# A graph layer and eight experts on one core: a drain inside GpSimd's last pass, and SP waiting for the last scatters

## The chip, the core and the metric

The kernel runs on one core of a Trainium2 chip (trn2). The metric is the device time of one execution in microseconds, the median of several runs, lower being better. The engines are TensorE (PE), VectorE (DVE), ScalarE (ACT), GpSimd (POOL) and SP, which here only sends DMAs.

## The reference

`x` is 2048 rows of 512, `adj` a 2048 x 2048 matrix. The first half adds a quantised graph layer, the second a mixture of eight experts with one expert for each row:

```python
support = relu(quant(layernorm(x)) @ quant(weight))
x = x + adj @ quant(support)                      # with the scaling factors
t = layernorm(x)
probs = softmax(t @ gate_w); e = argmax(probs)    # at most 640 rows for an expert
x = x + probs[e] * (relu(t @ w1[e]) @ w2[e])      # w1: 512 x 2048, w2: 2048 x 512
```

## The kernel before

Every engine's program is written out by hand in one block, with semaphores between them. TensorE first makes the support rows and then `adj @ support` by row tiles of 128; each finished tile of `x` goes out to HBM, to `out` and, normalised, to `xn_rows` (GpSimd sends both, 16 plain DMAs each). The choice of an expert and the place in its list are worked out while the last tiles run, and become a table of row numbers, `slot_idx`.

Then comes one pass for each expert (and for each second half of an expert with more than 320 rows). Here that is n_pass = 8 passes. A pass takes up to 320 rows in three segments of 128, 128 and 64 (`NSEG` = 3). TensorE multiplies them by `w1` and `w2` in split precision; SP loads the weights, 64 transfers of 1 MB. ScalarE and VectorE split the weights and copy the results.

GpSimd's part in the passes is indirect DMAs, each by one column of 128 (or 64) row numbers. `gather(p)` fetches the normalised rows of a later pass from `xn_rows` (3 DMAs). `residual(p)` copies the row numbers into `idx_s`, fetches the rows of `out` that the pass will add to (3 DMAs into `xres`, part of `fb`) and the rows' probabilities (3 DMAs into `p_s`). `scatter(done, c)` waits for `fin_ready[c]`, which VectorE raises when it has `xres + p_s * y` of segment c in place (L1006), and writes the rows to `out` (L431). The results of a pass are turned and summed during the next pass, so the scatters of the last pass stand behind the loop, at the very end.

The loop of GpSimd over p = 1 to n_pass - 1 (L444) does three scatters, waits until they have landed, then `residual(p)` and, if there is a further pass, `gather(p + 2)`. Behind the loop come the three scatters of the last pass and three waits on `scattered[c]`, with `wait_apart`: a wait and an increment of a counter that nothing waits for (L72 and L73 hold its two instructions). The DMAs of GpSimd raise their semaphore by 16 when their data has landed.

When an engine's program ends, the block (L77 is where the profile puts it) has each engine execute a DRAIN, and then a barrier of all engines ends the kernel. SP's program ends after a read of the number of passes (L332) and an `If` for passes beyond the eighth, which isn't taken here. The program opens (L1410) with a drain and a barrier of the same form.

Of the kernel before, what the change touches and what calls it, by code (L numbers as in the profile page):

```python
# [14 lines left out]
NSEG = len(SLOT_TILES)  # L15
# [53 lines left out]
def wait_apart(engine, sem, value, tick):  # L69


    engine.wait_ge(sem, value)  # L72
    engine.sem_inc(tick, 1)  # L73


def gnn_moe_kernel(nc, x_in, adj_in, w_in, scal_in, gate_in, experts_in, out, xn_rows, prob_rows):
    with ExitStack() as ctx:  # L77
# [6 lines left out]
        def sem(name):  # L84
            return ctx.enter_context(nc.semaphore(name))
# [114 lines left out]
        pool_tick = sem("pool_tick")  # L200
        vec_tick = sem("vec_tick")
        pe_tick = sem("pe_tick")
        scal_ready = sem("scal_ready")
        need_ready = sem("need_ready")
        w_stat_ready = sem("w_stat_ready")
# [50 lines left out]
        scattered = [sem(f"scattered{c}") for c in range(NSEG)]  # L256
# [29 lines left out]
        def _(sp):  # L286
# [33 lines left out]
            def load_pass(p, e):  # L320
                for i in range(2 * NC):
                    load_item(p, e, i, freed(p, i))
# [10 lines left out]
            with sp.If(n_pass > E):  # L333
                with sp.Fori(E, n_pass) as p:
                    e = sp.value_load(tab_i[0:1, 0, bass.ds(p, 1)], min_val=0, max_val=E - 1)
                    load_pass(p, e)

        @block.gpsimd
        def _(pool):
            ch = Chain(pool, pool_s)  # L340
# [59 lines left out]
            n_pass = pool.value_load(tab_i[0:1, 3, 0:1], min_val=E, max_val=E + MAX_OVER)  # L400

            def gather(p):

                col = pool.value_load(tab_i[0:1, 1, bass.ds(p, 1)], min_val=0, max_val=COLS - NSEG)
                wait_apart(pool, xt_full, NSEG * p, pool_tick)
                nc.gpsimd.tensor_copy(idx_g[:], slot_idx[:, bass.ds(col, NSEG)]).then_inc(staged, 1)
                wait_apart(pool, staged, p, pool_tick)
                for c, n in enumerate(SLOT_TILES):
                    gather_dma(c, n, idx_g)

            def residual(p):

                col = pool.value_load(tab_i[0:1, 1, bass.ds(p, 1)], min_val=0, max_val=COLS - NSEG)
                nc.gpsimd.tensor_copy(idx_s[:], slot_idx[:, bass.ds(col, NSEG)]).then_inc(picked, 1)
                wait_apart(pool, picked, p + 1, pool_tick)
                for c, n in enumerate(SLOT_TILES):
                    nc.gpsimd.indirect_dma_start(
                        out=xres[0:n, c, :], out_offset=None, in_=out[:, :],
                        in_offset=bass.IndirectOffsetOnAxis(ap=idx_s[0:n, c:c + 1], axis=0),
                        bounds_check=T - 1, oob_is_err=False).then_inc(x1_in[c], 16)  # L420
                for c, n in enumerate(SLOT_TILES):
                    nc.gpsimd.indirect_dma_start(
                        out=p_s[0:n, c:c + 1], out_offset=None, in_=prob_rows[:, :],
                        in_offset=bass.IndirectOffsetOnAxis(ap=idx_s[0:n, c:c + 1], axis=0),
                        bounds_check=T - 1, oob_is_err=False).then_inc(x1_in[c], 16)

            def scatter(done, c):

                n = SLOT_TILES[c]
                wait_apart(pool, fin_ready[c], done + FIN_0[c], pool_tick)  # L430
                nc.gpsimd.indirect_dma_start(  # L431
                    out=out[:, :], out_offset=bass.IndirectOffsetOnAxis(ap=idx_s[0:n, c:c + 1], axis=0),
                    in_=xres[0:n, c, :], in_offset=None,
                    bounds_check=T - 1, oob_is_err=False).then_inc(scattered[c], 16)
# [9 lines left out]
            with pool.Fori(1, n_pass) as p:  # L444
                for c in range(NSEG):
                    scatter(p, c)
                for c in range(NSEG):
                    wait_apart(pool, scattered[c], 16 * p, pool_tick)
                residual(p)
                with pool.If(p + 1 < n_pass):  # L450
                    gather(p + 2)
                    pool.nop()
            for c in range(NSEG):
                scatter(n_pass, c)
            for c in range(NSEG):
                wait_apart(pool, scattered[c], 16 * n_pass, pool_tick)

        @block.scalar
        def _(act):
# [959 lines left out]
```

## Time and profile before

| | us |
|---|---|
| median of 3 runs | 668.8 (668.13 to 671.25) |
| the profiled execution | 668.8 |
| its span in the profile | 667.2 |
| TensorE busy | 598.7 |
| VectorE busy | 412.1 |
| ScalarE busy | 296.9 |
| GpSimd busy | 136.8 |

The span runs from the first to the last instruction of the program; the 1.6 us between it and the execution's time lie around it. Times in the rows are counted from the start of the span. An instruction shown with the engine's name and a q (POOLq, SPq) is one of that engine's sequencer, which takes waits, register work, branches and drains, and hands the rest to the engine; these don't count as busy.

### The profile page before, as it was taken

Reading aid. Unit: us, or ns where it says so; the run is one execution under the profiler, and the core shown is the slowest. Engines: PE = TensorE matmul, PEld = TensorE weight load, DVE = VectorE, ACT = ScalarE, POOL = GpSimd, SP = SyncE. Lnnn points to the kernel's source line nnn. Section 1 sums busy time; section 2 is a strip of 40 time slices with the busy share of each in tenths; the row PEclk is TensorE's granted clock in tenths of the full one; section 3 lists DMA queues with packets and bytes.
Section 4 is the critical chain, followed back from the end, with each engine's and each line's share of the span. In section 5 each row is a group of like instructions: output and inputs, shape, how many; then the busy total and the mean of one; then the engine's idle time right before and its main releaser. Section 6 shows DMA issues by size and latency. Waiting matters only on the chain.

```text
span 667.2 us, 13600 instructions
## 1 busy us (share of the span) xinstructions
PE 598.7 (90%) x4240; PEld 556.4 (83%) x4241; DVE 412.1 (62%) x866; ACT 296.9 (44%) x577; POOL 136.8 (21%) x186
## 2 busy tenths in 40 slices
PE   1799999999972899999999999999999999999991
PEld 1578778888861899999999999999999999999980
DVE  7997685666864456666665666666556666665631
ACT  1788353333211345545444544544445454544420
POOL 3100121111014402001600610520331150060041
PEclk9999989999995899999999999999999999999996
DMA  8504484554112434533653465455453464364011
GB/s 322 247 1 190 152 321 174 189 187 177 62 64 60 157 126 172 229 151 138 241 210 140 172 231 200 155 178 204 191 181 157 167 252 172 142 235 177 26 36 36
DMA packets 21399, 110.45 MB, mean 166 GB/s; under 512 B 5101, under 2 KB 5117, under 8 KB 10752
## 3 DMA queue, kind: packets, MB, share of 16 engines
q1 hardware_dynamic: 12816, 89.15, 35.1%
q0 software_dynamic: 8560, 21.01, 9.0%
q8 instruction: 12, 0.20, 0.1%
q14 instruction: 11, 0.09, 0.0%
HBM read 100.30 MB, written 13.64 MB: 171 GB/s over the span
## 4 chain that ended last, share of the span: by engine, by line
PE 84%; DVE 6%; issue 5%; ACT 2%; DMA 1%; POOL 0%; SPq 0%; DVEq 0%; POOLq 0%; ACTq 0%
PE row_acc L1279 30%; PE y_acc L1290 29%; PE row_acc L1143 13%; PE y_acc L1090 2%; PE y_acc L1137 2%; PE tp L1269 2%; PE tp L1261 2%; PE row_acc L1080 2%; ACT hi L466 1%; DMA x<-x_rows 1%; DVE bn L679 1%; PE tp L1127 1%; DVE lo L625 1%; PE tp L1101 1%; DMA fb<-xn_rows,slot_idx 1%
## 5 line engine op out<-in xcount | busy, mean ns | idle before, releaser
L1279 PE MATMUL row_acc<-S,hi 128*128 x1024 | 200.5, 292 | 21.3 <-issue 21.3
L1290 PE MATMUL y_acc<-fr,hi 128*128 128x256 f32 (+3 forms) x1024 | 196.4, 288 | 0.0
L1279 PEld LDWEIGHTS row_acc<-S,hi 128*128 128x128 f32 x1024 | 162.4, 191 | 28.7 <-issue 28.7
L793 DVE TENSOR_TENSOR lo<-raw,hi 128x512 fp32r<-128x512 f32 x256 | 165.4, 688 | 2.6
L1290 PEld LDWEIGHTS y_acc<-fr,hi 128*128 128x128 f32 x1024 | 161.0, 190 | 0.0
L1279 PE MATMUL row_acc<-S,lo 128*128 x512 | 147.7, 288 | 0.0
L1290 PE MATMUL y_acc<-fr,lo 128*128 128x256 f32 (+3 forms) x512 | 147.2, 287 | 0.0
L523 ACT ACTIVATE hi<-raw 128x512 fp32r<-128x512 f32 x256 | 146.3, 622 | 0.0
L1046 DVE SCALAR_TENSOR_TENSOR fr<-row_acc,fr 128x320 fp32r<-128x320 f32 x128 | 62.7, 490 | 128.9 <-ACT fr L602 128.9
L602 ACT ACTIVATE fr<-row_acc 128x320 fp32r<-128x320 f32 x128 | 56.0, 438 | 165.7 <-PE row_acc L1279 165.0
L1279 PEld LDWEIGHTS row_acc<-S,lo 128*128 128x128 f32 x512 | 97.8, 191 | 0.0
L1290 PEld LDWEIGHTS y_acc<-fr,lo 128*128 128x128 f32 x512 | 97.2, 190 | 0.0
L1143 PE MATMUL row_acc<-S,hi 128*128 128x512 f32 x208 | 85.1, 409 | 0.0
L1143 PE MATMUL row_acc<-S,lo 128*128 128x512 f32 x208 | 82.2, 395 | 0.0
L431 POOL DMA_INDIRECT out_rows<-fb,idx_s x24 | 23.7, 987 | 258.8 <-DVE fb L1006 258.2
L625 DVE SCALAR_TENSOR_TENSOR lo<-raw,con,hi 128x512 fp32r<-128x512 f32 x64 | 44.6, 744 | 6.4 <-ACT hi L466 6.2
L1143 PEld LDWEIGHTS row_acc<-S,hi 128*128 128x128 f32 x208 | 39.7, 191 | 7.8
L1143 PEld LDWEIGHTS row_acc<-S,lo 128*128 128x128 f32 x208 | 39.7, 191 | 7.7
L466 ACT ACTIVATE hi<-raw,con 128x512 fp32r<-128x512 f32 x64 | 42.0, 711 | 5.6 <-PE y_acc L1090 5.5
L570 ACT ACTIVATE S<-tp 128x512 f32 (+3 forms) x27 | 14.2, 526 | 63.1 <-PE tp L1261 63.1
L993 DVE TENSOR_TENSOR S<-tp,S 128x512 f32 (+3 forms) x27 | 16.3, 603 | 30.7 <-ACT S L570 30.7
L385 POOL DMA_DIRECT2D out_rows<-fb x16 | 8.9, 557 | 124.6 <-DVE fb L777 67.7
(194 smaller groups left out, 538.2 us busy)
## 6 DMA issues: line engine op xcount, KB each, us to landing
raw<-experts SPq DMA_DIRECT2D x64, 1024.0 KB, 6.2
raw<-adj_tiles SPq DMA_DIRECT2D x16, 1024.0 KB, 5.3
out_rows<-fb POOLq DMA_DIRECT2D x16, 256.0 KB, 2.4
xn_rows<-x POOLq DMA_DIRECT2D x16, 256.0 KB, 2.3
x<-x_rows SPq DMA_DIRECT2D x3, 1024.0 KB, 10.3
fb<-gnn_weight SPq DMA_DIRECT2D x2, 512.0 KB, 4.7
x<-x_rows SPq DMA_DIRECT2D x2, 512.0 KB, 6.7
fb<-xn_rows,idx_g POOLq DMA_INDIRECT x24, 6.1
```

The source lines that it names most:

```text
L431: nc.gpsimd.indirect_dma_start(out=out[:, :], out_offset=bass.IndirectOffsetOnAxis(ap=idx_s[0:n, c:c + 1], axis=0), in_=xres[0:n, c, :], i ...
L466: nc.scalar.activation(piece(hi, slot, j), piece(raw, slot, j), ACT.Copy if scale is None else ACT.Identity, scale=1.0 if scale is None el ...
L523: nc.scalar.activation(piece(hi, slot, j), piece(raw, item % RING, j), ACT.Copy).then_inc(hi_ready, 1)
L570: nc.scalar.activation(dst, tp[(c + 1) % 2][:, 0:KD * n].rearrange("p (k n) -> p k n", k=KD), ACT.Copy) \
L602: nc.scalar.activation(h_hi[:, s % 2, :], row_acc[s % 2][:, 0:HALF], ACT.Relu) \
L625: v.scalar_tensor_tensor(out=piece(lo, slot, j), in0=a, scalar=scale, in1=b, op0=ALU.mult, op1=ALU.subtract).then_inc(lo_ready, 1)
L793: v.tensor_tensor(piece(lo, slot, j), piece(raw, item % RING, j), piece(hi, slot, j).bitcast(F32), ALU.subtract).then_inc(lo_ready, 1)
L993: v.tensor_tensor(x_lo, tp[(c + 1) % 2][:, 0:KD * n].rearrange("p (k n) -> p k n", k=KD), x_hi.bitcast(F32), ALU.subtract).then_inc(xt_lo, 1)
L1046: v.scalar_tensor_tensor(out=h_lo[:, s % 2, :], in0=row_acc[s % 2][:, 0:HALF], scalar=0.0, in1=h_hi[:, s % 2, :].bitcast(F32), op0=ALU.max ...
L1143: last = mm(row_acc[j % 2][:], part[:, j, jt * P:(jt + 1) * P], S[:, jt, :], start=(jt == 0 and part is hi), stop=(jt == NT - 1 and part i ...
L1279: last = mm(row_acc[i % 2][:, 0:w], a[:, 0, at:at + P], b(k, w), start=(k == 0 and m == 0), stop=(k == KD - 1 and m == 2))
L1290: last = mm(y_acc[k][:, 0:w], a[:, 1, at:at + P], b[:, i % 2, 0:w], start=False, stop=False, skip_group_check=True)
```

## The change

GpSimd gets one `drain` behind its loop over the passes, ahead of the three last scatters. The three waits for the landing of these scatters are taken off GpSimd and put at the end of SP's program, with a counter `sync_tick` of their own. Everything else is the same.

```diff
--- before.py
+++ after.py
@@ -200,6 +200,7 @@
         pool_tick = sem("pool_tick")
         vec_tick = sem("vec_tick")
         pe_tick = sem("pe_tick")
+        sync_tick = sem("sync_tick")
         scal_ready = sem("scal_ready")
         need_ready = sem("need_ready")
         w_stat_ready = sem("w_stat_ready")
@@ -335,6 +336,9 @@
                     e = sp.value_load(tab_i[0:1, 0, bass.ds(p, 1)], min_val=0, max_val=E - 1)
                     load_pass(p, e)
 
+            for c in range(NSEG):
+                wait_apart(sp, scattered[c], 16 * n_pass, sync_tick)
+
         @block.gpsimd
         def _(pool):
             ch = Chain(pool, pool_s)
@@ -450,10 +454,9 @@
                 with pool.If(p + 1 < n_pass):
                     gather(p + 2)
                     pool.nop()
+            nc.gpsimd.drain()
             for c in range(NSEG):
                 scatter(n_pass, c)
-            for c in range(NSEG):
-                wait_apart(pool, scattered[c], 16 * n_pass, pool_tick)
 
         @block.scalar
         def _(act):
```

## Rows read from the trace of the kernel before

**Rows 1.** The page: busy time, and the chain that ended last, by engine.

```profile
PE 598.7 (90%) x4240; PEld 556.4 (83%) x4241; DVE 412.1 (62%) x866; ACT 296.9 (44%) x577; POOL 136.8 (21%) x186
...
PE 84%; DVE 6%; issue 5%; ACT 2%; DMA 1%; POOL 0%; SPq 0%; DVEq 0%; POOLq 0%; ACTq 0%
```

**Rows 2.** The chain of waits, from 648 us: start us, us, what.

```profile
651.35 0.76 DVE fb L1006
...
655.67 0.92 POOL out_rows L431
```

**Rows 3.** Windows of the end: busy us (instructions) by engine, clock, DMA share, GB/s.

```profile
657.00:658.00 1.00, 0.00 (x0) 0.00 (x0) 0.00 (x0) 0.00 (x0) 0.00 (x0) 0.50 0.30 72
658.00:659.00 1.00, 0.00 (x0) 0.00 (x0) 0.00 (x0) 0.00 (x0) 0.00 (x0) 0.50 0.00 0
...
665.00:667.20 2.20, 0.00 (x0) 0.00 (x0) 0.00 (x0) 0.00 (x0) 0.00 (x0) 0.50 0.00 0
```

**Rows 4.** Instructions of L77, the block's end: ns min/median/max, start us.

```profile
L77 POOLq EVENT_SEMAPHORE  x2: 17/17/17, 667.0 to 667.1; - x2
L77 SPq DRAIN  x1: 7/7/7, 613.3 to 613.3; - x1
L77 ACTq DRAIN  x1: 792/792/792, 649.4 to 649.4; - x1
L77 PEldq DRAIN  x1: 702/702/702, 652.2 to 652.2; - x1
L77 DVEq DRAIN  x1: 784/784/784, 652.9 to 652.9; - x1
L77 POOLq DRAIN  x1: 8815/8815/8815, 658.1 to 658.1; - x1
```

**Rows 5.** Instructions of L73, GpSimd's, from the same kind of view.

```profile
L73 POOLq EVENT_SEMAPHORE  x104: 17/17/17, 75.7 to 658.1; - x104
```

**Rows 6.** Instructions of L1410, the program's opening, from the same kind of view.

```profile
L1410 POOLq DRAIN  x1: 168/168/168, 0.5 to 0.5; - x1
```

**Rows 7.** Timeline of GpSimd, first microsecond: start us, us, what.

```profile
0.56 0.10 POOL L1410 MEMSET const-uint8-127<- 128x1 uint8 x1
```

**Rows 8.** The view of DMA issues, GpSimd's: count, KB each, us to landing.

```profile
out_rows<-fb POOLq DMA_DIRECT2D x16, 256.0 KB, 2.4
xn_rows<-x POOLq DMA_DIRECT2D x16, 256.0 KB, 2.3
...
fb<-xn_rows,idx_g POOLq DMA_INDIRECT x24, 6.1
fb<-out_rows,idx_s POOLq DMA_INDIRECT x24
p_s<-prob_rows,idx_s POOLq DMA_INDIRECT x24
out_rows<-fb,idx_s POOLq DMA_INDIRECT x24, 2.7
fb<-xn_rows,slot_idx POOLq DMA_INDIRECT x3, 2.9
...
prob_rows<-probT POOLq DMA_DIRECT2D x1, 8.0 KB, 2.8
```

**Rows 9.** Instructions of L444, GpSimd's loop over the passes.

```profile
L444 POOLq COMPARE_BRANCH  x7: 40/50/58, 328.8 to 645.0; - x7
```

**Rows 10.** Timeline of GpSimd from 640 us: start us, us, what, idle before.

```profile
648.14 0.95 POOL L422 DMA_INDIRECT p_s<-prob_rows,idx_s  x1 [0.30 <-issue]
653.02 1.04 POOL L431 DMA_INDIRECT out_rows<-fb,idx_s  x1 [3.93 <-DVE fb L1006]
```

**Rows 11.** Timeline of ScalarE from 645 us.

```profile
649.42 0.77 ACT L577 ACTIVATE fb<-y_acc 128x320 f32<-128x320 f32 x2 [2.87 <-PE y_acc L1290]
```

**Rows 12.** Windows of the last gathers' landing, columns as in rows 3.

```profile
649.50:650.00 0.50, 0.00 (x0) 0.00 (x0) 0.50 (x2) 0.50 (x2) 0.00 (x0) 1.00 0.04 1
```

## The prediction

> **What bounds the kernel now.** I read the page first, then the chain of waits, then the engines by short windows of the last stretch, and last the instructions at the line where all engines leave the program. The page says that TensorE is busy for 90% of the span and that 84% of the chain that ended last is TensorE [rows 1]. The change leaves TensorE's, VectorE's and ScalarE's programs alone, so it can only move the part after their last work. The chain of waits gives that part: VectorE's first final sum ends at 652.11, GpSimd then sends the three last scatters, and the chain ends with the third at 655.67 + 0.92 = 656.59 us, 10.6 us ahead of the end of the span [rows 2]. The windows say what those 10.6 us hold: packets until about 658, then nothing on any engine and no DMA at all for 9 us [rows 3]. The list of instructions at the leaving line names it. GpSimd's DRAIN starts at 658.1 and takes 8815 ns, the barrier's semaphore events follow at 667.0 to 667.1 [rows 4]. The other four engines' drains there take 7 to 792 ns, and have ended by 653.7. So the end of the kernel is: last scatter sent, its data landed (GpSimd's last semaphore event of the scatter waits is at 658.1 [rows 5]), 8.8 us of drain, 0.25 us of barrier.
>
> **What the 8.8 us are.** The same instruction appears once more on GpSimd, at 0.5 us, where no DMA had been sent: 168 ns, ending under 0.1 us behind the engine's last memset (0.56 + 0.10 = 0.66) [rows 6, 7]. When the late one starts, the scatters have landed and GpSimd has been idle for 1.5 us. So its 8.8 us are neither a fixed price of any drain nor a wait for data. What differs is that GpSimd has sent DMAs: 24 + 24 + 24 + 24 indirect ones, 3 with slot_idx, 16 + 16 + 1 plain ones, 132 in all [rows 8]. The nearest reading is a bookkeeping that costs something for each DMA since the last drain, 8815 / 132 = 67 ns each. The other reading, a fixed price once any DMA was sent, is the rival on the slower side below.
>
> The Trainium skill, in "VectorE: DVE Perf Modes", section "The DRAIN you can't avoid", puts the drains of a program's frame at about 12 ns on all five engines; by it neither drain would count and the sum would be the moved waits alone, no change. The trace disagrees: 8815 ns, and the row decides.
>
> **The change part by part.**
>
> *The drain ahead of the last scatters.* GpSimd's sequencer runs ahead of its cores: it passes the loop's last branch at 645.0 [rows 9], so it reaches the new drain there. Its cores are still writing descriptors for the last residual gathers, the third p_s gather from 648.14 to 649.09, and they idle from then to 653.02, 3.9 us, the only cover [rows 10]. When the bookkeeping can begin is not shown for GpSimd with work in flight. The nearest rows are the memset drain above and ScalarE's at the leaving line: it starts at 649.4, takes 0.79, and ends within 0.05 us of ScalarE's last copy at 649.42 + 0.77 [rows 4, 11]. These drains sit until their engine is quiet. I take it that the bookkeeping starts at 649.1, and keep 645.0 as the other bound. The data of those gathers have landed about 1 us later (the window from 649.5 has the last packets [rows 12], and with a landing's own time I put it at 650.1), which lies under the bookkeeping if it goes in order of issue; at worst the start is 650.1.
>
> Length: 129 of the 132 DMAs are behind it, 129 x 0.067 = 8.6 us. It ends at 649.1 + 8.6 = 657.7.
>
> *What is queued behind it.* The three scatters, in order. VectorE's sums are all done by 653.6, so the waits on fin_ready cost nothing by then. From a release to the start of a scatter the trace has 0.91 us (652.11 to 653.02) [rows 2, 10]; with the register operation and the event that now also stand behind the drain, 1.0. The first scatter starts at 658.7 where it was 653.0, 5.7 us late. That is the price of the edit: 8.6 us of work against 3.9 us of cover, and 1.0 us of dispatch that had lain under VectorE's work. The three go out back to back as they did (3.57 us from the first start to the last end) and the third ends at 662.3. Nobody but the end of the kernel waits for them.
>
> *The final drain.* It keeps 3 DMAs, 0.2 us, and has to see the last landing: 658.1 - 656.6 = 1.5 us behind the third scatter, so 663.8. Bounds for what it keeps: under 0.1 us behind the landing (the memset drain) and the full 8.8 us. I take 0.1.
>
> *The waits on SP.* SP left its program at 613.3 [rows 4], its n_pass load is earlier work that it does already. It now stays for three waits and three semaphore increments, of 17 ns each by GpSimd's row of them [rows 5]; they are satisfied with the landing that the end waits for anyway. Behind them stands only SP's own drain of 7 ns, and who waits for that is the barrier. Cost 0 to 0.1 us, inside the 0.1 above; if GpSimd's final drain were long, SP would be hidden altogether. What the move takes off GpSimd: its final drain may be reached before the landing, at 662.3 instead of 663.8, worth something only if that drain is still long. No DMA is sent from SP here, and none is moved past its queue; the loads of weights have all been issued.
>
> *Sum.* 663.8 + 0.1 + 0.25 of barrier = 664.15 against 667.2: 3.05 us saved. In parts: the final drain 8.8 to 0.1, and 5.7 given back. The profiled run took 668.8 us with a span of 667.2, and the median of the runs is also 668.8, so the forecast is 668.8 - 3.05 = 665.7 us.
>
> **Rivals.**
>
> A, *the forecast*: bookkeeping for each DMA, cleared by a drain, begun when the cores are quiet. 665.7. If it begins only when the gathers have landed (650.1), 1.0 later: 666.7 (A2). For it: the two drains that end just behind their engine's last work.
>
> B, *bookkeeping overlaps*: the sequencer works through its list from 645.0 on, while the cores still write descriptors. 645.0 + 8.6 = 653.6, first scatter at 654.6, 1.6 late; saved 8.8 - 0.1 - 1.6 = 7.1, so 661.7. For it: the sequencer is free from 645.0 and most of the list is long landed; against it the rows of the other drains. The Trainium skill, in "PSUM — Partial Sum Buffer", section "Engine vs sequencer instructions", has it that a drain waits for the engine to go fully idle; by that B falls, and ScalarE's 0.79 us agree.
>
> C, *slower*: once DMAs have been sent a drain costs 8.8 us each time, or it doesn't clear the list. The first ends at 649.1 + 8.8 = 657.9, the scatters end at 662.5, and the second, now begun at 662.5 since the waits are SP's, ends at 671.3; span 671.5, time 673.1. For it: nothing in the trace shows two drains with DMAs ahead of both, and the early one at 0.5 us had none. Against it: nothing needs 8.8 us when all is landed, unless it is a count. The sign turns where the final drain keeps more than 0.1 + 3.05 = 3.1 of its 8.8 us. If in C the first began at 645.0 it would be 668.8 + 0.3: no change (C2).
>
> D, *the drain does not do what it says*: it returns at once in the middle of the program and the final one stays 8.8 us; only the moved waits count, 658.1 to 656.6, 1.5 us at best: 667.3 to 668.8.
>
> **How the numbers follow.** A 0.47, A2 0.10, B 0.22, C 0.12, C2 0.03, D 0.06. The likeliest is A, 665.7. A and A2 with B and their terms' bounds (0.5 us for the walk and dispatch below B, 1 us above A2) give 661.0 to 667.9, which holds some 0.8; C, C2 and a part of D are left out. About 0.5%, 3.3 us, is what a measurement of this kernel can tell from no change, so the line for faster is 665.5, next to the forecast: of A I count 0.42 as faster, all of B, a little of A2, 0.44 in all. Same: the rest of A and A2, C2 and D, 0.43. Slower: C, with a margin, 0.13.
>
> **What would show it.** In the profile after: a second long DRAIN on GpSimd, of 8.6 us of its own behind the last p_s gather (record from 645.0 to about 657.7 in A, to 653.6 in B), the first scatter at 658.7 (A) or 654.6 (B), and the DRAIN at the leaving line ending within 0.2 us of the last landing (A, B) or taking 8.8 us again (C, D). The forecast is wrong if bookkeeping goes by something other than the number of DMAs, if it begins before the cores are quiet, or if the final drain does not shrink.

## The result, and the profile after

The changed kernel takes 664.93 us, median of 20 runs, against 668.05 us for the kernel before in the same comparison: a ratio of 0.9953, 95% interval 0.9940 to 0.9966, or 3.1 us less. The forecast had 3.05 us less; its 665.7 us stood on the 668.8 of the first three runs, where the 20 runs of the kernel before have 668.05. The profiled execution took 665.54 us with a span of 663.9.

The view of the instructions at the block's end (ns min/median/max, first and last start in us), which answers to [rows 4]:

```profile
L77 POOLq EVENT_SEMAPHORE  x2: 17/17/17, 663.7 to 663.8; - x2
L77 ACTq DRAIN  x1: 792/792/792, 649.2 to 649.2; - x1
L77 PEldq DRAIN  x1: 702/702/702, 652.0 to 652.0; - x1
L77 DVEq DRAIN  x1: 780/780/780, 652.7 to 652.7; - x1
L77 POOLq DRAIN  x1: 4056/4056/4056, 659.6 to 659.6; - x1
L77 SPq DRAIN  x1: 7/7/7, 663.6 to 663.6; - x1
```

GpSimd's last drain now ends at 659.65 + 4.06 = 663.7, as soon as it may: the first part of its record is time in which the last two scatters were still to be written and landed. The other drains are what they were. The new drain, in the same view:

```profile
L457 POOLq DRAIN  x1: 12565/12565/12565, 644.9 to 644.9; - x1
```

and the waits, GpSimd's and now SP's, which answer to [rows 5]; SP's last starts at 663.6, when the last scatter has landed:

```profile
L73 POOLq EVENT_SEMAPHORE  x101: 17/17/17, 75.5 to 659.0; - x101
...
L73 SPq EVENT_SEMAPHORE  x3: 17/17/17, 661.3 to 663.6; - x3
```

GpSimd's timeline, which answers to [rows 10]:

```profile
647.96 0.96 POOL L426 DMA_INDIRECT p_s<-prob_rows,idx_s  x1 [0.30 <-issue]
658.51 1.04 POOL L435 DMA_INDIRECT out_rows<-fb,idx_s  x1 [9.59 <-issue]
659.86 0.99 POOL L435 DMA_INDIRECT out_rows<-fb,idx_s  x1 [0.30 <-issue]
661.16 0.93 POOL L435 DMA_INDIRECT out_rows<-fb,idx_s  x1 [0.31 <-issue]
```

The third p_s gather ends at 648.92. The first scatter starts at 658.51, 9.59 us later, where it was 3.93. Its wait is no longer put down to VectorE but to "issue", because what holds it is the drain on GpSimd's own sequencer. The chain of waits has the same stretch:

```profile
644.94 1.42 POOLq L457
...
647.96 0.96 POOL p_s L426
648.92 8.61 issue
...
661.16 0.93 POOL out_rows L435
```

The record of the drain starts at 644.94 and lasts 12.57 us, so it ends at 657.50, 8.58 us behind the cores' last work. The windows (columns as in [rows 3]) show an idle stretch as before, but ahead of the scatters and not behind them:

```profile
655.00:660.00 5.00, 0.00 (x0) 0.00 (x0) 0.00 (x0) 0.00 (x0) 1.19 (x2) 0.51 0.00 0
660.00:661.00 1.00, 0.00 (x0) 0.00 (x0) 0.00 (x0) 0.00 (x0) 0.85 (x1) 0.50 0.68 262
...
663.00:663.90 0.90, 0.00 (x0) 0.00 (x0) 0.00 (x0) 0.00 (x0) 0.00 (x0) 0.50 0.01 0
```

From the end of the third p_s gather to the end of the span the kernel before needs 667.2 - 649.1 = 18.1 us, this one 663.9 - 648.9 = 15.0. That difference is the whole 3.1 us.

### The profile page after: what moved, and what is told of

Same layout as the page of the kernel before. It is cut to its first block, busy times and chain, and to the rows that moved or that the text cites. A ratio compares the mean times of both kernels' runs of the same rounds, so it can differ in the third digit from the quotient of the medians.

```text
span 663.9 us, 13601 instructions
## 1 busy us (share of the span) xinstructions
PE 597.0 (90%) x4240; PEld 555.6 (84%) x4241; DVE 412.0 (62%) x866; ACT 296.8 (45%) x577; POOL 135.4 (20%) x186
## 4 chain that ended last, share of the span: by engine, by line
PE 79%; DVE 7%; issue 7%; ACT 3%; DMA 1%; POOL 1%; POOLq 1%; DVEq 0%; SPq 0%; ACTq 0%
PE row_acc L1282 30%; PE y_acc L1293 28%; PE row_acc L1146 11%; PE y_acc L1093 2%; PE y_acc L1140 2%; PE tp L1264 2%; PE tp L1272 2%; ACT hi L469 1%; DVE bn L682 1%; PE row_acc L1083 1%; PE tp L1130 1%; DVE lo L628 1%; DMA fb<-gnn_weight 1%; DVE fb L742 1%; PE tp L1104 1%
## 6 DMA issues: line engine op xcount, KB each, us to landing
x<-x_rows SPq DMA_DIRECT2D x3, 1024.0 KB, 10.4
```

## The experiments

The table has the kernels that were timed against the kernel before in repeated runs. "Tail" is the span less the end of the third p_s gather. It leaves out the work ahead, whose end lies between 647.2 and 650.8 in these profiled runs without any change to it. In the versions marked with a star the gather ends some 0.6 us nearer to VectorE's sums, for a reason that no edit explains: the first scatter starts 3.3 us behind it, where the kernel before has 3.9. The next column is free of this. It is the span less the start of VectorE's first final sum, which releases the first scatter wherever no drain holds it up.

| kernel | ratio to before (95% interval) | tail, us | end behind VectorE's first final sum, us | final drain behind the last scatter's end, us |
|---|---|---|---|---|
| before | 1 | 18.1 | 15.8 | 1.5 wait, then 8.8 |
| the change | 0.9953 (0.9940 to 0.9966) | 15.0 | 12.8 | 1.6 |
| drain only | 0.9969 (0.9955 to 0.9983) | 15.2 | 13.0 | 1.5 wait, then 0.3 |
| waits only | 0.9985 (0.9971 to 0.9999) | 16.5 | 14.3 | 8.8 |
| drain before the loop* | 0.9938 (0.9923 to 0.9954) | 14.1 | 12.4 | 6.9 |
| drain in each pass* | 0.9872 (0.9849 to 0.9896) | 9.1 | 7.5 | 2.0 |
| in each pass and behind the loop | 0.9887 (0.9866 to 0.9909) | 9.3 | 7.1 | 1.6 |
| no GpSimd drain at the end* | 0.9855 (0.9838 to 0.9872) | 8.8 | 7.1 | none |
| thirty more DMAs* | 0.9977 (0.9959 to 0.9996) | 16.7 | 15.2 | 1.5 wait, then 7.8 |
| drain after six DMAs* | 1.0027 (1.0014 to 1.0039) | 19.1 | 17.4 | 1.5 wait, then 10.4 |

A time difference in microseconds below is the ratio's distance from 1, times the time of the kernel before. The waits for the last scatters stand on SP, as in the change, in "waits only", "drain before the loop" and the three versions behind it in the table; in "drain only" and in the two last ones they stay on GpSimd. "List" is used below for whatever the drain works through; the runs show only what it costs.

### The two parts alone

The first two runs take the change apart. The theory was the forecast's: the drain costs so much for each DMA since the last one. The rival was that the gain comes from the moved waits.

```diff
+            nc.gpsimd.drain()
             for c in range(NSEG):
                 scatter(n_pass, c)
```

> Only the early drain; the waits for the last scatters stay on GpSimd. Theory (a drain costs 67 ns for each GpSimd DMA since the last drain, and starts when GpSimd's cores are quiet): the early drain ends 8.6 us behind the last p_s gather, the scatters are 5.5 us late, the final drain starts 0.1 us behind the last landing and keeps 3 DMAs, 0.2 to 0.3 us. Time 3.0 us under the kernel before, 0.1 to 0.3 over the full change. Rival (the gain came from the moved waits): no gain or slower, since the early drain then only delays.

```profile
L77 POOLq EVENT_SEMAPHORE  x2: 17/17/17, 663.2 to 663.3; - x2
...
L77 POOLq DRAIN  x1: 294/294/294, 662.9 to 662.9; - x1
```

The final drain takes 294 ns with three DMAs behind it, all landed. The time is 2.1 us under the kernel before (0.9969), the tail 0.2 us over the full change. The gain is for the most part the drain's; once the final drain is short, the moved waits bring only 0.2 us of tail, as expected. The 3.0 us of the expectation lies at the edge of the interval, the tail's 2.9 us is nearer.

```diff
-            for c in range(NSEG):
-                wait_apart(pool, scattered[c], 16 * n_pass, pool_tick)
...
+            for c in range(NSEG):
+                wait_apart(sp, scattered[c], 16 * n_pass, sync_tick)
```

> Only the moved waits; no early drain. Theory: GpSimd reaches the final drain before its last scatter is written, the count of 132 DMAs starts at the end of the last scatter (656.6) and runs beside the landing: it ends 8.8 us behind the last scatter instead of 1.5 + 8.8, so 1.5 us under the kernel before. Rival (the drain first waits for the last landing, then counts): no change, within 0.1 us.

The third scatter and the drain at the block's end:

```profile
657.09 0.93 POOL L435 DMA_INDIRECT out_rows<-fb,idx_s  x1 [0.30 <-issue]
```

```profile
L77 POOLq DRAIN  x1: 11190/11190/11190, 655.7 to 655.7; - x1
```

The scatter ends at 658.02 and the drain at 666.85: 8.82 us, with the landing under it. Before it was 1.5 us and then 8.8. The ratio 0.9985 is 1.0 us, the end behind VectorE's first sum is 1.5 us nearer, as expected. So the drain doesn't first wait for the last landing and then count; it waits for the cores and begins.

### The drain where GpSimd idles for longer

If a drain clears the list, it belongs where the idle time is long enough to hold it. The diff is against the changed kernel.

```diff
             with pool.Fori(1, n_pass) as p:
+                nc.gpsimd.drain()
                 for c in range(NSEG):
                     scatter(p, c)
...
-            nc.gpsimd.drain()
             for c in range(NSEG):
                 scatter(n_pass, c)
```

> The drain stands at the head of each of the seven passes of GpSimd's loop, ahead of its scatters, where GpSimd idles some 14 us; none behind the loop; waits on SP. Theory: the first drain (48 DMAs behind it) takes 3.2 us of its own, the next six (12 DMAs each) 0.8 us, all hidden; the final one has 12 DMAs (3 scatters, 6 residual gathers, 3 last scatters), 0.8 us under the landing of 1.5 us. The last scatters start on time, the span ends 0.4 us behind the last landing, 8.6 us under the kernel before (some 660.0). Rival (fixed price once DMAs were sent): 8.8 us for every drain, the final one too, 1.5 us under before at best.

The time falls by 8.6 us (0.9872), almost the whole of the old drain, and the rival of a fixed price is gone. The drains inside the loop, the one at the end, and SP's waits:

```profile
L449 POOLq DRAIN  x7: 7242/8889/9463, 261.0 to 593.7; - x7
```

```profile
L77 POOLq DRAIN  x1: 4335/4335/4335, 652.6 to 652.6; - x1
```

```profile
L73 SPq EVENT_SEMAPHORE  x3: 17/17/17, 654.2 to 656.4; - x3
```

Two things came out otherwise than expected. The drains in the loop are long, 7.2 to 9.5 us of record: they stand behind the gathers for a later pass, whose data need a median of 6.5 us to land in this run, and the drain waits for them. It is hidden in six of the seven passes. In the first pass the gather's writing ends at 263.8, the drain at 261.0 + 7.2 = 268.3, and the scatter comes at 286.3, when VectorE releases it:

```profile
262.67 1.11 POOL L380 DMA_INDIRECT fb<-xn_rows,idx_g  x1 [0.30 <-issue]
286.25 1.04 POOL L435 DMA_INDIRECT out_rows<-fb,idx_s  x1 [22.47 <-DVE fb L1009]
...
552.35 1.05 POOL L435 DMA_INDIRECT out_rows<-fb,idx_s  x1 [7.78 <-issue]
```

In the sixth pass (the last line) it isn't. The idle stretch ahead of the first scatter is 22.4 us in the first pass of the kernel before, but only 7.0 to 9.8 us in the six others, not some 14, and 7.0 in this one. The drain ends at 551.34 and the scatter starts 7.8 us behind the gather, 0.8 us late. The next scatter waits for VectorE again, so this delay doesn't reach the end.

And the final one, with 12 DMAs, ends at 652.62 + 4.34 = 656.95, 0.54 us behind the last landing by the semaphore's record, although the work for 12, 1.0 us at the price found below, had 1.4 us between the cores' last work and that landing. With 3 DMAs, in the change, that distance is 0.17 us. So a part of the price, (0.54 - 0.17) / 9 = 41 ns for each DMA, comes only when everything has landed. The first drain in the loop, with 48 DMAs, agrees: the last gather has landed at 266.26 by its semaphore, the drain ends 2.02 us behind it, and 48 x 41 ns are 1.97 us.

The same with one more drain behind the loop:

```diff
             with pool.Fori(1, n_pass) as p:
+                nc.gpsimd.drain()
...
             nc.gpsimd.drain()
             for c in range(NSEG):
                 scatter(n_pass, c)
```

> The drain at the head of each pass and once more behind the loop; waits on SP. Theory: the one behind the loop has 9 DMAs whose data land at about 650.3 and ends 0.4 us behind that, under the cover that lasts to 652; the scatters are on time; the final drain has 3 DMAs and ends 0.17 us behind the last landing where the version with the drain in the loop alone had 0.54. Time 660.0, the same as that version within what can be measured; in the trace the end lies 0.4 us nearer to the last landing. Rival (every drain costs some us more): the scatters are late, 1 us or more slower than that version.

```profile
L458 POOLq DRAIN  x1: 6293/6293/6293, 642.5 to 642.5; - x1
```

```profile
L77 POOLq DRAIN  x1: 3959/3959/3959, 652.4 to 652.4; - x1
```

The drain behind the loop, with 9 DMAs, ends at 642.55 + 6.29 = 648.84, 1.6 us behind the last p_s gather and well inside the cover of 3.9. The scatters are on time. The final one ends 0.16 us behind the landing. The difference to the version before it can't be seen in the times (0.9887 and 0.9872, intervals that overlap); in the trace the end lies 7.1 us behind VectorE's first sum, where it was 7.5.

Then the suspected cost alone, taken away. The program's block can be closed without a drain of GpSimd; SP still waits for the scatters, and the early drain is left out too, so the comparison is with "waits only".

```diff
-        block = ctx.enter_context(nc.Block())
+        block = ctx.enter_context(nc.Block(no_gpsimd_drain=True))
```

> The block is closed without GpSimd's drain; the waits for the last scatters are on SP as in the change, and there is no early drain. Theory (the drain alone is what stands between the last landing and the barrier): the span ends 0.3 us behind the last landing, 658.4, 8.8 us under the kernel before, 660.0 in time. Rival (something else of that length ends there, such as a reset of the DMA queues): the end stays where it is.

```profile
L77 SPq EVENT_SEMAPHORE  x2: 17/17/17, 657.8 to 657.9; - x2
L77 POOLq EVENT_SEMAPHORE  x2: 17/17/17, 657.8 to 657.9; - x2
...
L77 SPq DRAIN  x1: 7/7/7, 657.7 to 657.7; - x1
```

Nothing else of that length stands there: SP's drain is at 657.7, the barrier's events at 657.8, the end at 658.0. The ratio is 0.9855 (9.7 us), a little over the 8.8 expected; the end behind VectorE's first sum goes from 15.85 to 7.08 us, which are the 8.8. Its ratio is the lowest of all, but its interval overlaps those of both versions with a drain in each pass, and the trace puts it level with the second of them. Whether anything else needs this drain, no run here shows.

### What the price goes by

The forecast had 8815 ns / 132 = 67 ns for each DMA. Thirty tiny ones were to show it.

```diff
             gather(1)
             pool.wait_ge(prob_set, 1)
+            for i in range(30):
+                pool.dma_start(tiny[:, i:i + 1], scal_in[0:1, 0:1]).then_inc(tiny_in, 16)
+            pool.wait_ge(tiny_in, 16 * 30)
```

> The kernel before with 30 more GpSimd DMAs of 4 bytes each in GpSimd's idle time ahead of the first residual gathers, waited for there; nothing else reads them. Theory (price for each DMA): the final drain has 162 DMAs, 8.8 + 2.0 = 10.8 us, and the kernel is 2.0 us slower. Rival (price by the descriptors or bytes that were sent): 30 transfers of one row against some 17000 rows add under 0.1 us, the drain stays 8.8. Rival (fixed price): the drain stays 8.8.

```profile
L77 POOLq DRAIN  x1: 7753/7753/7753, 656.9 to 656.9; - x1
```

All three theories missed. The final drain got shorter, 7.75 us with 162 DMAs, 1.06 us under the kernel before, and the kernel 1.5 us faster (0.9977). Neither the count nor the bytes can give less for more. So the list must lose entries somewhere, and the price for each must be found where it doesn't. Two kernels that only measure put drains behind known numbers of DMAs, all landed, into a buffer (`spare`, the later `xres`) that nothing reads before it is filled anew:

```diff
+            for n in (10, 20, 40, 80, 120, 160):
+                for i in range(n):
+                    pool.dma_start(spare[0:1, i:i + 1], scal_in[0:1, 0:1]).then_inc(tiny_in, 16)
+                n_tiny += n
+                wait_apart(pool, tiny_in, 16 * n_tiny, pool_tick)
+                nc.gpsimd.drain()
+            for n in (10, 40, 80, 120):
+                for i in range(n):
+                    pool.dma_start(spare[:, 12 * i:12 * i + 12], xn_rows[0:P, 0:12]).then_inc(rows_in, 16)
+                n_rows += n
+                wait_apart(pool, rows_in, 16 * n_rows, pool_tick)
+                nc.gpsimd.drain()
             residual(0)
```

> A kernel that measures only: the kernel before with eleven drains in GpSimd's program ahead of the first residual gathers, each with all earlier DMAs landed. Behind the first are 39 DMAs; behind the others 10, 20, 40, 80, 120, 160 transfers of 4 bytes, then 10, 40, 80, 120 transfers of 128 rows of 48 bytes, all into an unused buffer. The whole gets some 400 us longer. Theory (77 ns for each DMA, whatever its size): 3.05, then 0.8, 1.6, 3.1, 6.2, then less than 77 ns for each at 120 and 160; the transfers of 128 rows the same 0.8, 3.1, 6.2. Rival (price by descriptors, 16 times as many for 128 rows or more): the small ones cost a fraction of this, the ones of 128 rows the full price.

The instructions of the two lines, one drain at a time: after 10, 80, 120 and 160 tiny transfers, then after 10, 80 and 120 of 128 rows.

```profile
L454 POOLq DRAIN  x1: 859/859/859, 229.4 to 229.4; - x1
...
L454 POOLq DRAIN  x1: 6571/6571/6571, 317.4 to 317.4; - x1
...
L454 POOLq DRAIN  x1: 9837/9837/9837, 385.5 to 385.5; - x1
...
L454 POOLq DRAIN  x1: 2651/2651/2651, 479.5 to 479.5; - x1
...
L460 POOLq DRAIN  x1: 859/859/859, 489.5 to 489.5; - x1
...
L460 POOLq DRAIN  x1: 6576/6576/6576, 562.2 to 562.2; - x1
...
L460 POOLq DRAIN  x1: 609/609/609, 638.4 to 638.4; - x1
```

Between 10 and 120 tiny transfers the drain grows by (9837 - 859) / 110 = 81.6 ns for each, and 0.04 us are left at zero. The transfers of 128 rows cost the same, 859 and 6576 ns for 10 and 80: the price goes by the DMA, not by rows or bytes. It holds for the kernel's own indirect DMAs too. Behind the last drain of the series GpSimd sends 93 DMAs, all of them indirect, and the drain at the block's end costs 7653 ns, where 93 x 81.6 + 40 are 7629:

```profile
L77 POOLq DRAIN  x1: 7653/7653/7653, 1028.0 to 1028.0; - x1
```

In the series, at 160 tiny ones the drain costs what 32 would, at 120 large ones what 7 would. The breaks were then looked for, with 126, 127, 128, 129 and 132 tiny transfers and 112, 113, 114, 116 and 127 of 128 rows in place of the numbers above:

> A kernel that measures only, made as the series before: behind its drains, all earlier DMAs landed, are 39 DMAs, then 126, 127, 128, 129 and 132 transfers of 4 bytes, then 112, 113, 114, 116 and 127 transfers of 128 rows of 48 bytes. Theory (the list is emptied at the 128th DMA, and at the 114th where each has 128 rows, as 160 left 32 and 120 left 7): small ones 10.3, 10.4, then about 0, 0.1 and 0.4 us; those of 128 rows 9.2, 9.3, then about 0.1, 0.2 and 1.1 us. Rival (the two short drains of the first series came from time that had passed, or the place in a ring that a drain doesn't reset): no break between 127 and 128, or one at another count.

After 128, 129 and 132 tiny transfers, then after 113, 114 and 127 large ones:

```profile
L454 POOLq DRAIN  x1: 10491/10491/10491, 436.4 to 436.4; - x1
...
L454 POOLq DRAIN  x1: 119/119/119, 515.3 to 515.3; - x1
...
L454 POOLq DRAIN  x1: 371/371/371, 585.4 to 585.4; - x1
...
L460 POOLq DRAIN  x1: 9266/9266/9266, 719.7 to 719.7; - x1
...
L460 POOLq DRAIN  x1: 124/124/124, 794.9 to 794.9; - x1
...
L460 POOLq DRAIN  x1: 1186/1186/1186, 935.6 to 935.6; - x1
```

128 cost 10.49 us and 129 cost 0.12; 113 large ones cost 9.27 us and 114 cost 0.12. The list is emptied when the 129th tiny or the 114th large transfer comes, and counts on from there (132 leave 4, 127 leave 14). The expectation had the first break one too low. In the kernel itself the drop is partial. At 81.6 ns, 8815 ns are 107.5 DMAs of 132, and in the change 8.58 us are 104.7 of 129, if its work starts when the cores are quiet. These two lengths differ by 2.8 DMAs where the lists differ by 3, which bears that start out.

One drain before GpSimd's loop leaves 84, below any break. There is none behind the loop:

```diff
+            nc.gpsimd.drain()
             with pool.Fori(1, n_pass) as p:
```

> One drain ahead of GpSimd's loop over the passes, none behind it; waits on SP. 48 DMAs are behind it, 84 are left for the final drain. The first four runs left this: a drain takes about 0.05 us plus 77 ns for each DMA since the last one, of which some 41 ns only come once all have landed, and 132 DMAs cost as little as 113 would. Theory (linear up to some number between 48 and 129, then less): the final drain takes 84 x 0.077 + 0.05 = 6.5 us behind the last scatter, the end of the span lies 6.8 us behind the last scatter instead of 10.6, 3.8 us under the kernel before. Rival (a drain with most landed costs some fixed amount near 8): 1.5 us under at best, and 10 us if the final drain keeps little.

```profile
655.56 0.93 POOL L435 DMA_INDIRECT out_rows<-fb,idx_s  x1 [0.30 <-issue]
```

```profile
L77 POOLq DRAIN  x1: 9289/9289/9289, 654.1 to 654.1; - x1
```

The last scatter ends at 656.49, the drain at 663.42: 6.93 us, and 84 x 0.0816 + 0.04 = 6.89. (The expectation's 6.5 used 77 ns; the series wasn't measured yet.) The time fell by 4.1 us where 3.8 was expected; by the trace the end is 3.4 us nearer to VectorE's first sum, which is 1.5 + 8.8 - 6.9.

And the sharpest test: a drain that leaves a few DMAs fewer than the break makes the end longer. The second kernel has `j == 0` in place of `j == 2`.

```diff
-            with pool.Fori(0, NT // RING) as g:
+            for j in range(RING):
+                rows_dma(j, j)
+                if j == 2:
+                    nc.gpsimd.drain()
+            with pool.Fori(1, NT // RING) as g:
```

> The kernel before with one drain after GpSimd's first six DMAs, far ahead of the end; the waits on GpSimd as before. 126 DMAs are left for the final drain. The series gave 82 ns for each DMA up to 120 behind a drain, and far less at 160. Theory (82 ns each up to about 127, and something is dropped from the list when it reaches 128): 126 x 0.082 + 0.04 = 10.4 us of final drain, against 8.8 with 132: the kernel gets 1.6 us slower by one drain more and six DMAs fewer in the list. Rival (the list loses entries for another reason, at another place): 8.8 less 6 x 0.08, 8.3 us, 0.5 us under the kernel before.

```profile
L77 POOLq DRAIN  x1: 10363/10363/10363, 659.3 to 659.3; - x1
```

> The same with the drain after the first two DMAs: 130 are left for the final one. Theory (list loses entries at 128): about the 8.6 to 8.8 us of 129 and 132 DMAs, less than the kernel with 126. Rival: 8.6, more than the kernel with 126.

```profile
L77 POOLq DRAIN  x1: 8815/8815/8815, 656.6 to 656.6; - x1
```

126 DMAs left: 10.36 us, with 10.4 expected, and the kernel is 1.8 us slower (1.0027, interval above 1; 1.5 us by the trace). 130 left: 8.815 us, to the nanosecond what 132 cost before, and the end lies as far behind VectorE's first sum (15.8 us) as there. This version ran once, but its edit differs from the other only in the place of the drain, so the loss isn't that of the loop's unrolled first round. An added drain at the wrong place is a loss. The number that is lost differs, 22.5 of 130 here and 24.5 of 132 before, but what is left is the same 107.5. In this kernel, in the kernel before and in the change (24.3 of 129) it is as if what GpSimd sent up to about its 25th DMA were gone from the list.

## Why the prediction was right

**What the end consists of.** Shown: with the drain taken away the end lies 0.4 us behind the last landing.

**The start of the early drain.** The prediction took 649.1, when the cores are quiet, and not 645.0 (B) or the landing at 650.1 (A2). The record from 644.94 to 657.50 lasts 12.57 us, of which 8.58 lie behind the cores' last work; B would have ended it at 653.5. "Waits only" says the same of the final drain, 8.82 us from the last scatter's end with the landing inside, where the same 132 DMAs cost 8.815 us with all landed. The rule of the Trainium skill, "PSUM — Partial Sum Buffer", section "Engine vs sequencer instructions", that a drain waits until the engine is idle, agrees with these rows. The figure of about 12 ns, in the Trainium skill, "VectorE: DVE Perf Modes", section "The DRAIN you can't avoid", is for the drains of the preamble and postamble. GpSimd's drains inside the program and at the block's end do not go by it once it has sent DMAs: 119 ns with one of them in the list, 10.49 us with 128.

**Its length.** Forecast 8.6 us, measured 8.58. The step behind it was mis-sized: "8815 / 132 = 67 ns each" is 81.6 ns each for a list that at 132 DMAs had already lost some 24. Since the change drains at 129, three away from where the price was read, and the list has lost the same entries at both places, the two errors cancel. That is luck: 84 DMAs at 67 ns are 5.6 us and were 6.93, 126 are 8.4 and were 10.36. The prediction had named as a sign of being wrong that the bookkeeping goes by something other than the number of DMAs. In part it does, since 132 DMAs cost less than 126.

**What is queued behind it.** The first scatter was forecast at 658.7, 9.6 us behind the last p_s gather. It started 9.59 us behind it. The three went out in 3.57 us (658.51 to 662.08), forecast 3.57.

**The final drain.** Forecast 1.5 us of landing and 0.1; measured 1.6 from the last scatter's end to the drain's (662.08 to 663.70). The order is not quite the forecast's: about half of each DMA's 82 ns comes after everything has landed. With 3 DMAs that is 0.17 us.

**The waits on SP.** Forecast 0 to 0.1 us; the tail with them on GpSimd is 0.2 us longer. Moving them alone brings 1.0 us in the times and 1.5 by the trace, as rival D had priced the move (1.5).

**The rivals.** C, a fixed price or a list that a drain doesn't clear, fell with the change itself, where the final drain ends 0.17 us behind the last landing; in "drain only" it takes 0.29 us for three DMAs. D fell with it. For the sign, the prediction put the turn at a final drain that keeps 3.1 us; it kept 0.2.

**The boundary at 0.5%.** The gain of 0.47% lies just inside "same" as the prediction drew the line, with an interval of 0.34 to 0.60% on both sides of it; the prediction had given faster and same nearly even chances.

**Left open.** Why the kernel's own list loses 22 to 25 entries and the series' all of them; what the list's length is measured in, since 128 tiny transfers and 113 large ones fit; why thirty tiny DMAs make it lose some 67 (7753 ns are 94.5 DMAs, and 94 follow the tiny ones); and the 0.6 us between the last p_s gather and VectorE's sums.

## What to carry to other kernels

Look at the DRAIN of GpSimd where the program ends: after many DMAs from GpSimd it can take 9 or 10 us with nothing else running. Put a drain where GpSimd idles long enough to hold it and early enough that few DMAs follow, or close the block without it if the outputs' semaphores are waited for elsewhere; here this was worth 7.5 to 9.7 us by the times and 8.4 to 8.8 by the traces, where the change, with 8.6 us of drain in 3.9 us of cover, kept 3.1. Count what is left in the list after an added drain, since fewer DMAs at the end cost more where a break was passed before.

## What the hardware showed that was not expected

A GpSimd drain costs 0.04 us plus 81.6 ns for each DMA since the last one, the same for 4 bytes and for 128 rows, up to 128 tiny ones (10.49 us) or 113 of 128 rows (9.27 us); with one more it costs 0.12 us. About 41 ns of the 81.6 can't be hidden under the landing of the last DMA. And an early drain that left 126 DMAs in place of 132 made the kernel 1.8 us slower.
